# Dense expert passes: sums handed over bank by bank, a table built earlier, rounding and the last store in pieces

### What does this kernel compute?

```python
# layer 2: 8 experts of width 256; layer 3: 8 experts of width 512
h   = act(xn @ Wg[e]) * (xn @ Wu[e])
x  += g_ffn * sum_e w[token, e] * (h @ Wd[e])

# layer 3 attention: the queries' input and output are rounded first
def _qdq(x):
    s = jnp.maximum(jnp.max(jnp.abs(x), axis=-1, keepdims=True) / 127.0, 1e-08)
    return jnp.clip(jnp.round(x / s), -127.0, 127.0) * s
```

### Which lines change?

VectorE signals `out_read` twice for a sum, after the second and after the fourth token tile, and TensorE waits for the first signal before it writes bank 6 and for the second before it writes bank 7; all other waits on `out_read` count double. The table `a3_pick` is built at step 0 of the first half's stage in place of step 6, behind a wait on `x_2`. VectorE rounds the first two token tiles at step 6 and the other two at step 7, where it rounded four at step 7. The last half's store goes out as two transfers of two token tiles.

```diff
-            for h in range(2):
-                sp.wait_ge(sem("out_read"), EXPERTS_AT[2 + h] + E3)
-                sp.dma_start(out.rearrange("b s d -> s b d")[:, 4 * h:4 * h + 4, :], x[:, 4 * h:4 * h + 4, :])\
-                    .then_inc(sem("out_done"), 16)
-            sp.wait_ge(sem("out_done"), 16 * 2)
+            for lo, hi in ((0, 4), (4, 6), (6, 8)):
+                sp.wait_ge(sem("out_read"), 2 * (EXPERTS_AT[2 + lo // 4] + E3) - hi % 4 // 2)
+                sp.dma_start(out.rearrange("b s d -> s b d")[:, lo:hi, :], x[:, lo:hi, :]).then_inc(sem("out_done"), 16)
+            sp.wait_ge(sem("out_done"), 16 * 3)
...
             def picks():
+                pool.wait_ge(sem("x_2"), B)
                 link(nc.gpsimd.memset(a3_nm, 0.0))
...
-                    if s == 6 and h == 0:
+                    if s == 0 and h == 0:
                         picks()
...
                 pe.wait_ge(sem("h_lo"), HALVES + g + 1)
-                if first and g:
-                    pe.wait_ge(sem("out_read"), EXPERTS_AT[p] + k // per)
-                elif first:
+                if first and not g:
                     pe.wait_ge(sem("golden"), 1)
                 for t in range(4):
+                    if first and g and t % 2 == 0:
+                        pe.wait_ge(sem("out_read"), 2 * (EXPERTS_AT[p] + k // per) - 1 + t // 2)
...
-                dve.wait_ge(sem("out_read"), EXPERTS_AT[p] + e)
+                dve.wait_ge(sem("out_read"), 2 * (EXPERTS_AT[p] + e))
                 for t in range(4 * h, 4 * h + 4):
...
-                ins.then_inc(sem("out_read"), 1)
+                    if t % 2:
+                        ins.then_inc(sem("out_read"), 1)
...
                     if s == 2:
-                        dve.wait_ge(sem("out_read"), EXPERTS_AT[h] + E2)
+                        dve.wait_ge(sem("out_read"), 2 * (EXPERTS_AT[h] + E2))
...
-                    if s == 7:
-                        whole_round(xn[:, :, :], 0, sl)
+                    if s in (6, 7):
+                        whole_round(xn[:, :, :], 0, slice(4 * h + 2 * (s - 6), 4 * h + 2 * (s - 6) + 2))
```

### What did one profiled run look like?

One profiled execution on the slowest core, in us unless ns is written; L12 is line 12 of the kernel. 1 busy time (PEld: TensorE's weight loads), 2 busy tenths in 40 slices (PEclk: granted clock), 3 DMA queues, 4 the chain that ended last, 5 costly groups with the idle time before them and its releaser, 6 DMA issues.

```text
span 1011.3 us, 17167 instructions
## 1 busy us (share of the span) xinstructions
PE 844.6 (84%) x6369; PEld 526.1 (52%) x6369; DVE 678.9 (67%) x1402; ACT 520.6 (51%) x840; POOL 327.4 (32%) x267
## 2 busy tenths in 40 slices
PE   5978999867308787797978999889799899999997
PEld 3434665454206666574545555555355555555654
DVE  7995889777916777276346479767777657744444
ACT  4714355444307787336568743664456885433332
POOL 2631333322663555303035662101455235100000
PEclk9987999987758999897789999999999999999999
DMA  8974443310235777331013453111465445433332
GB/s 270 328 267 110 124 117 110 88 48 1 90 126 191 236 253 239 119 115 49 16 32 125 123 163 110 60 48 33 125 188 157 126 128 176 136 95 110 94 103 80
DMA packets 60191, 129.12 MB, mean 128 GB/s; under 512 B 9267, under 2 KB 25025, under 8 KB 60114
## 3 DMA queue, kind: packets, MB, share of 16 engines
q1 hardware_dynamic: 55506, 119.17, 38.0%
q0 software_dynamic: 4608, 8.94, 2.4%
HBM read 83.95 MB, written 48.27 MB: 131 GB/s over the span
## 4 chain that ended last, share of the span: by engine, by line
PE 44%; DVE 17%; issue 15%; ACT 9%; POOL 7%; DMA 6%; SPq 1%; POOLq 0%; ACTq 0%; DVEq 0%
PE ps L1450 17%; PE ps L1466 8%; DMA arena<-seats 4%; POOL seats L743 3%; PE ps L1809 2%; DVE x L2298 2%; PE ps L1795 1%; PE ps L1729 1%; PE ps L1393 1%; PE ps L1537 1%; POOL arena L706 1%; POOL W L762 1%; ACT arena L1294 1%; DVE stats L2016 1%; PE ps L1354 1%
## 5 line engine op out<-in xcount | busy, mean ns | idle before, releaser
L1450 PE MATMUL ps<-turned_buf,W 128*128 128x512 f16 x576 | 133.8, 382 | 3.8 <-ACT ctx_sb L1016 1.7
L1450 PE MATMUL ps<-turned_buf,wb 128*128 128x512 f16 x576 | 132.6, 379 | 2.5 <-DVE ctx_sb L2282 2.0
L2282 DVE SCALAR_TENSOR_TENSOR ctx_sb<-ps,ctx_sb 128x512 f32<-128x512 f32 x96 | 66.2, 690 | 101.0 <-PE ps L1450 74.0
L2289 DVE TENSOR_TENSOR ctxT<-ctx_sb,ctxT 128x512 f16<-128x512 f32 x96 | 72.3, 753 | 62.7 <-ACT ctxT L1024 62.2
L762 POOL TENSOR_SCALAR W<-W 128x768 f32<-128x768 f32 x32 | 69.7, 2179 | 126.6 <-ACT wb L1036 65.6
L1024 ACT ACTIVATE ctxT<-ctx_sb 128x512 f16<-128x512 f32 x96 | 60.2, 627 | 93.9 <-DVE ctx_sb L2282 93.8
L1016 ACT ACTIVATE ctx_sb<-ps 128x512 f32<-128x512 f32 x96 | 57.2, 596 | 97.6 <-PE ps L1450 97.4
L1450 PEld LDWEIGHTS ps<-turned_buf,W 128*128 128x128 f16 x576 | 55.6, 99 | 65.4 <-issue 5.3
L1393 PE MATMUL ps<-turned_buf,W 128*128 128x512 f16 x360 | 87.2, 396 | 2.5 <-issue 2.5
L1450 PEld LDWEIGHTS ps<-turned_buf,wb 128*128 128x128 f16 x576 | 55.3, 98 | 62.3 <-DVE ctx_sb L2282 3.0
L750 POOL DMA_INDIRECT slots<-arena x64 | 62.2, 972 | 59.6 <-ACT arena L1087 48.8
(11 more groups left out here) (411 smaller groups left out, 1698.4 us busy)
## 6 DMA issues: line engine op xcount, KB each, us to landing
W<-in_w SPq DMA_DIRECT2D x77, 384.0 KB, 3.6
seats<-k_st SPq DMA_DIRECT2D x8, 1152.0 KB, 10.9
arena<-seats SPq DMA_DIRECT2D x32, 288.0 KB
kept<-W SPq DMA_DIRECT2D x24, 384.0 KB, 4.1
kept<-wb SPq DMA_DIRECT2D x24, 384.0 KB, 4.2
W<-kept SPq DMA_DIRECT2D x24, 384.0 KB
wb<-kept SPq DMA_DIRECT2D x24, 384.0 KB
wb<-in_w SPq DMA_DIRECT2D x18, 384.0 KB, 11.0
```

Source lines behind the costliest of these rows:

```text
L1450: last = nc.tensor.matmul(bank(4 + n), w4[k % 4][:, w, n * D + c * P:n * D + (c + 1) * P], x16[:, i, c, half * HALF:(half + 1) * HALF], st ...
L2282: nc.vector.scalar_tensor_tensor(h_g[:, g % 2, :], bank(5), 1.0 / WSCALE, h_s[:, g % 2, :], ALU.mult, ALU.mult).then_inc(sem("gated"), 1)
L2289: nc.vector.tensor_tensor(h_16[:, g % 2, 1, :], h_g[:, g % 2, :], h_16[:, g % 2, 0, :], ALU.subtract)\
```

### How fast was the old version?

| what | value |
|---|---|
| timed runs, median (lowest to highest) | 1019.78 us (1016.92 to 1020.14) |
| profiled execution, its own time | 1013.12 us |
| its span | 1011.3 us |
| TensorE busy | 844.6 us, 84% of the span |
| VectorE busy | 678.9 us, 67% |
| ScalarE busy | 520.6 us, 51% |
| GpSimd busy | 327.4 us, 32% |
| share of the chain that ended last | TensorE 44%, VectorE 17%, issue 15%, ScalarE 9%, GpSimd 7%, DMA 6% |
| VectorE's adds of the sums (L2298), 128 operations | 52.9 us, mean 475 ns |

### What happened to the run time?

The kernel needs nearly the same time, 0.47% less.

The changed kernel took 1014.22 us (median of 20 runs, 1011.38 to 1021.0) against 1019.53 us of the kernel before, timed beside it (20 runs, 1014.83 to 1024.78): ratio 0.9953, 95% interval 0.9936 to 0.9969, so 3.2 to 6.5 us faster. Its profiled execution took 1013.01 us. Medians in this document take in every run, the ratios only the fast ones, so a ratio need not be the quotient of the two medians beside it.

The account below looks back on a forecast made before the run. From 520 us TensorE was taken to bound the kernel through the dense experts; sums 4 + table 1.2 + rounding 0.5 + store 0.5 - cost 0.7 = 5.5 us gained, giving 1014.3 us, range 1009 to 1019.

Parts of the forecast that it names:

- The sums, forecast 4 us: Dense experts: handing both banks over separately shortens TensorE's nine waits by 6 us; after part comes back, 4 us counted.
- TensorE's nine waits: TensorE waiting at experts' changes of hands for VectorE to read both banks: 8.4 us together, none over 1.6 us.
- as forecast for a wait: Each of the nine waits on sums shortens by about 0.65 us, the first bank being free about 0.8 us earlier.
- The other sums have no wait and gain nothing.: Sums outside the nine waits: TensorE has no wait there, so bank-by-bank release gains nothing.
- The rival: Expert's first down product, 1.46 against 1.31 us: second waits cost 4.6 us more, time about 1021 us; no own chance given.
- 0.7 us that I charged for signals and waits: Cost in TensorE's stream of 32 more signals and some 31 more waits: 0.7 us.
- The table, forecast 1.2 us: GpSimd's pick table built before the stage's first norm avoids VectorE's rounding: 1.6 us lost to overlap, 1.2 us counted.
- The rounding in two, forecast 0.5 us of gain: VectorE serves a waiting gate product between two rounding pieces: 0.5 us in each half, half lasting, 0.5 us.
- The last store, forecast 0.5 us: Kernel's end, 3.4 us for 512 KB after the adds: half leaving 0.8 us earlier gains 0.5 us.

### Why was the prediction right in the time and only in part about the place?

The forecast of 1014.3 us met a measured 1014.22 us. The main cause of the gain is the hand-over of the experts' sums bank by bank, together with the last store in two: with these two alone the kernel took 1013.21 us against 1018.29 (ratio 0.9956, 0.9934 to 0.9978), as much as the whole change (0.9953, 0.9936 to 0.9969), while table and rounding alone gave 1019.09 us against 1018.29 (ratio 1.0, 0.9972 to 1.0028). Within the sums the traces put most on the late ones: from the 23rd sum to the 32nd the work takes 138.18 us in all four kernels whose late sums are waited for bank by bank and 140.64 or 140.65 us in all four others, 2.46 us less. The earlier sums add some 1.3 to 1.5 us, the store 0.8 us.

**The sums, forecast 4 us, all from TensorE's nine waits.** The size was near, the place in part wrong. Two of the nine waits are late, with no attention beside them; before the change they were 1.51 and 0.53 us:

```profile
867.39 1.47 PE L1466 MATMUL ps<-W,ctxT 128*128 128x256 f16 x12 [1.51 <-DVE x L2298]
...
884.28 1.47 PE L1466 MATMUL ps<-W,ctxT 128*128 128x256 f16 x12 [0.53 <-DVE x L2298]
```

The two intervals that hold them shrank by 0.7 us each, as forecast for a wait. The other seven, 6.4 of the 8.4 us, lie in the passes that run beside attention. With the bank-by-bank wait in those alone they fell to 1.8 us, but only 1.3 to 1.5 us of that is left in the stretch that holds them, the one interval left out in which TensorE's granted clock fell to 0.91; with this interval the stretch shrank by 0.4 us. TensorE then waited longer for others, 0.5 us more for the softmax, 0.7 us more for the hidden features of the next down product, and so on. I had let some 2.7 us of these seven stand (4 us less 0.65 for each late wait), about twice what did. These shares rest on single traces: in timed runs the early sums alone gave 1017.32 us against 1017.52 (ratio 1.0002, 0.9979 to 1.0025) and the late ones alone 1016.19 us against 1017.52 (ratio 0.9986, 0.9962 to 1.0011), neither clear of noise.

**"The other sums have no wait and gain nothing."** This step was wrong. In the last pass each of the seven further intervals shrank by 0.15 us, 1.05 us together, six of them from 15.75 to 15.60 us. The view of TensorE's waits shows none there; the starts of weight loads and products do. The timeline of the kernel before, weight loads (PEld) and products:

```profile
895.77 1.41 PEld L1466 LDWEIGHTS ps<-wb,ctxT 128*128 128x128 f16 x12
...
895.98 1.47 PE L1466 MATMUL ps<-wb,ctxT 128*128 128x256 f16 x12
...
898.23 1.65 DVE L2298 SCALAR_TENSOR_TENSOR x<-ps,arena,x 128x256 f32<-128x256 f32 x4
...
900.00 1.22 PEld L1466 LDWEIGHTS ps<-W,ctxT 128*128 128x128 f16 x12 [0.45 <-issue]
...
900.03 1.47 PE L1466 MATMUL ps<-W,ctxT 128*128 128x256 f16 x12
```

Ordinarily the first weight load starts 0.21 us ahead of its product, under the product before. At a sum it started at 900.00, right behind the adds' end at 898.23 + 1.65 = 899.88, and only 0.03 us ahead of its product, which stood 4.05 us behind the down product before it. With the change the load runs ahead again, and the distance is 3.90 us:

```profile
897.71 1.47 PE L1466 MATMUL ps<-wb,ctxT 128*128 128x256 f16 x12
...
901.39 1.41 PEld L1466 LDWEIGHTS ps<-W,ctxT 128*128 128x128 f16 x12
...
901.61 1.47 PE L1466 MATMUL ps<-W,ctxT 128*128 128x256 f16 x12
```

The Trainium skill, "TensorE: Matmul & The Clock Gate", section "Architectural detail: the array is 16× 32×32, not 1× 128×128", says that TensorE can pull a weight load ahead of products in flight; the 0.21 us agrees, and the row at 900.00 shows that the wait for the sum held the load back with the product.

So these seven products did wait. By the pace of 3.90 us each was due just as the adds ended, and it started 0.15 us after that end, as the product with the open wait of 1.51 us did (adds' end 865.60 + 1.65 = 867.25, product 867.39). That the late load by itself costs the 0.15 us is not shown: after the change, at the 24th sum, a load that started 0.12 us ahead of its product (885.88 and 886.00) came with no delay.

**The rival: a wait costs 0.15 us, a second one 4.6 us more in all.** An expert's first down product took 1.46 us where others take 1.31, and the fear was that every wait costs the difference. It was the late signal and not the price of waiting: with more waits it vanished, and with two signals but one joint wait in the late sums it stayed (1.46 us). Of the 0.7 us that I charged for signals and waits, the signals' part is not seen: with two signals and one wait the late stretch took 140.64 us, as before. What a second wait costs was not measured apart from what it gains.

**The table, forecast 1.2 us.** Right in place: with GpSimd's table built ahead of VectorE's rounding and nothing else changed, the four roundings fell from 2.77 to 1.13 us and the stretch from the first sum to the tenth by 1.66 us. Whether it reaches the end is open, since that kernel took 1018.28 us against 1018.29 (ratio 0.9982, 0.9951 to 1.0012). At its new place it delays a small operation to 0.74 us (0.17 before), while adds that read PSUM beside it keep their 1.65 us. The Trainium skill, "SBUF — State Buffer", section "Who interferes with whom", says that VectorE and GpSimd share a pair of ports, that VectorE takes this pair in its two-port modes, which a `tensor_scalar` can enter, and that whoever comes second is then held for the whole instruction. The trace of before agrees in the time, though no run shows the mode: the table began at 628.26 and ended at 630.48, and the rounding that began at 628.65 was held 1979 ns.

**The rounding in two, forecast 0.5 us of gain.** Wrong in sign where it stands: two stretches around it are longer by 0.23 and 0.56 us than in the changed kernel with the rounding in one piece, and a third by 0.6 us in the traces that can be compared there. In the second half the early piece, 0.93 us, runs ahead of adds that TensorE waits for. At the end it can't be told: without the split the kernel took 1013.25 us against 1018.29 (ratio 0.9943, 0.9917 to 0.9969).

**The last store, forecast 0.5 us.** 0.8 us: 5.06 us from the last sum to the end became 4.28.

What the traces show for sums and store, 2.46 + 0.8 + about 1.4 = 4.7 us, agrees with the 4.5 us by which the kernel with these two alone was faster. The parts don't simply add up: in the trace of the whole change the stretch from the first sum to the 23rd is 0.85 us shorter than before when the interval from the 19th to the 20th, with its dip (27.35 us at 0.94 against 25.72 at 1.00), is left out. What the table gives and the split rounding takes at the end stays open. That the forecast met the median to 0.1 us is luck: the sums' 4 us came out in size because the seven late sums that were put at nothing gave 1.05 us and the seven early waits about that much less than allowed, and the rounding's wrong sign stands against a charge of 0.7 us of which nothing was seen.

### What carries over to other kernels?

Release a PSUM buffer bank by bank where the matmul engine is the limit, and don't trust a list of waits to be complete: here seven short ones showed only in the starts of weight loads and in the distance from one product to the next. A wait that is shortened in a stretch that other engines hold up too pays only in part, here about a third; ask for each wait which stretch it stands in before summing it. Compare kernels that differ by half a per cent by stretches between the same instructions and by many timed runs, not by two profiled spans, and look at the granted clock of each stretch before you read its difference as an effect.

### What did the hardware show beside this?

No instruction ahead of the first sum was changed, yet its adds began between 538.46 and 548.71 us in the eight traces. The three latest starts (545.20 to 548.71) had a granted clock of 0.66 to 0.71 from 480 to 520 us, the other five 0.80 to 0.85; 1.00 is the upper of TensorE's two levels, 2.4 GHz, and a value between is the mean of a stretch partly at 1.2 GHz. The same stretch in the kernel before and in the one with table and rounding alone (first its own, then the other's; stretch, its us, busy time and instructions of PE, PEld, DVE, ACT and POOL, granted clock, DMA share, GB/s); the first sum began at 538.46 and 548.28 us:

```profile
480.00:520.00 40.00, 32.59 (x421) 20.34 (x422) 15.01 (x35) 25.88 (x33) 5.24 (x4) 0.85 0.07 21
```

```profile
480.00:520.00 40.00, 35.36 (x390) 20.02 (x387) 12.53 (x31) 21.56 (x27) 2.72 (x3) 0.67 0.11 35
```

A dip also came in the middle of the dense passes. In the changed kernel TensorE stood still for 2.40 us, waiting for the softmax; then the granted clock fell from 1.00 to a mean of 0.68 from 792 to 796 us, and twelve gate products took 4.15 us, where the kernel before took 2.76 at this place. Its timeline, and then its stretches with columns as above:

```profile
790.56 0.40 PE L1908 MATMUL ps<-k3T,arena 64*128 64x128 f16 x8 [2.40 <-ACT arena L1294]
...
791.70 4.15 PE L1450 MATMUL ps<-turned_buf,wb 128*128 128x512 f16 x12
```

```profile
784.00:788.00 4.00, 4.00 (x52) 2.43 (x50) 1.15 (x2) 3.96 (x6) 0.00 (x0) 1.00 0.83 270
788.00:792.00 4.00, 1.60 (x27) 0.79 (x26) 1.11 (x2) 3.09 (x5) 3.75 (x2) 0.89 0.06 25
792.00:796.00 4.00, 4.00 (x15) 1.68 (x14) 1.75 (x3) 3.03 (x4) 0.02 (x1) 0.68 0.66 200
```

The kernel before has a wait of 2.4 us on the same softmax and kept 1.00 from 760 to 800 us. So one execution pays some 1.5 us for such a wait and another doesn't. That is why the stretch from the first sum to the 23rd can be compared between kernels only interval by interval, without those in which the clock fell. Whether a change makes such dips more frequent these single traces don't tell; the kernel before has none in its trace, whose mean clock of 0.943 is near the top of its timed runs beside the experiments (0.930 to 0.945).
